# Second node pass: the products one step behind the feature copy, another order on ScalarE, four and eight slots

## What was changed

On TensorE the products go from lag 3 to lag 4, so that they use a transposed copy of the step before. ScalarE's order in a step was norm, copy, own_h, apply, scales, row_scale; it is now own_h, copy, apply, norm, scales, row_scale, and own_h, norm and scales have one lag more, as have the stages behind them on the other engines. The buffers x, x3, y and the factors have four slots for three, h has four for two, rec has eight for six, and the waits for free slots look back further by as much.

```diff
-        x, x3, y = sb("x", [P, 3, K4, D]), sb("x3", [P, 3, K4, D]), sb("y", [P, 3, K4, D])
-        rec = sb("rec", [P, 6, K4, 2 * HALF])
-        xT, h, square = sb("xT", [P, 2, 2, ROWS]), sb("h", [P, 2, K4, D]), sb("square", [P, K4, D])
+        x, x3, y = (sb(n, [P, 4, K4, D]) for n in ("x", "x3", "y"))
+        rec = sb("rec", [P, 8, K4, 2 * HALF])
+        xT, h, square = sb("xT", [P, 2, 2, ROWS]), sb("h", [P, 4, K4, D]), sb("square", [P, K4, D])
...
+        stage = lambda lag, fn: (lag, NG, 1, 0, fn)
...
-            skewed(sp, NG, [(0, load), (5, lambda t: store(t, c.x2_dram, rec, 6, "prod_read", sent2, 2)),
-                            (8, lambda t: store(t, c.x3_dram, x3, 3, "x3_done", sent3)),
-                            (9, lambda t: store(t, c.out, y, 3, "y_done", senty))], 6)
+            weave(sp, [stage(0, load), stage(6, lambda t: store(t, c.x2_dram, rec, 8, "prod_read", sent2, 2)),
+                       stage(9, lambda t: store(t, c.x3_dram, x3, 4, "x3_done", sent3)),
+                       stage(10, lambda t: store(t, c.out, y, 4, "y_done", senty))])
...
-                if not t.early(3):
-                    dve.wait_ge(sent3[v], 16 * t.turn(3))
-                    dve.wait_ge(s("y_done"), t.g - 2)
+                if not t.early(4):
+                    dve.wait_ge(sent3[v], 16 * t.turn(4))
+                    dve.wait_ge(s("y_done"), t.g - 3)
...
-            roots = [(lag, lambda t, fn=fn, n=n: fn(t, n)) for n in range(3) for lag, fn in ((6, n_root), (7, b_root), (2, a_root))]
-            skewed(dve, NG, roots + [(6, sum_up), (2, shift), (1, measure), (7, out)], 6)
+            roots = [(lag, lambda t, fn=fn, n=n: fn(t, n)) for n in range(3) for lag, fn in ((7, n_root), (8, b_root), (2, a_root))]
+            weave(dve, [stage(lag, fn) for lag, fn in roots + [(7, sum_up), (2, shift), (1, measure), (8, out)]])
...
-            skewed(pool, NG, [(4, positive), (8, twice)], 6)
+            weave(pool, [stage(5, positive), stage(9, twice)])
...
-            skewed(act, NG, [(5, norm), (3, copy), (4, own_h), (2, apply), (6, scales),
-                             (1, lambda t: row_scale(act, c, mv[:, 0, t.slot(2)], rs[:, t.slot(2), :], s, "a", t.g))], 6)
+            weave(act, [stage(5, own_h), stage(3, copy), stage(2, apply), stage(6, norm), stage(7, scales),
+                        stage(1, lambda t: row_scale(act, c, mv[:, 0, t.slot(2)], rs[:, t.slot(2), :], s, "a", t.g))])
...
-            skewed(pe, NG, [(3, product), (2, turn_x)], 6)
+            weave(pe, [stage(4, product), stage(2, turn_x)])
```

More of the change, by code:

```diff
@@ L1601, in node_pass_two @@
         sb = lambda n, shape, dt=F32: c.sb("n2_" + n, shape, dt, ctx=ctx)
-        x, x3, y = sb("x", [P, 3, K4, D]), sb("x3", [P, 3, K4, D]), sb("y", [P, 3, K4, D])
-        rec = sb("rec", [P, 6, K4, 2 * HALF])
-        xT, h, square = sb("xT", [P, 2, 2, ROWS]), sb("h", [P, 2, K4, D]), sb("square", [P, K4, D])
+        x, x3, y = (sb(n, [P, 4, K4, D]) for n in ("x", "x3", "y"))
+        rec = sb("rec", [P, 8, K4, 2 * HALF])
+        xT, h, square = sb("xT", [P, 2, 2, ROWS]), sb("h", [P, 4, K4, D]), sb("square", [P, K4, D])
         stats, mv, rs = sb("stats", [P, 2, K4, 6]), sb("mv", [P, 2, 2, K4, 2]), sb("rs", [P, 2, K4])
-        log, fac = sb("log", [P, 3, 2, K4]), sb("fac", [P, 3, 3, K4])
+        log, fac = sb("log", [P, 4, 2, K4]), sb("fac", [P, 4, 3, K4])
         ss, rn, guarded, off = (sb(n, [P, 2, K4]) for n in ("ss", "rn", "guarded", "off"))
@@ L1611, in node_pass_two @@
         s = signals(c, "n2_")
-        sent2 = [s(f"sent2_{u}") for u in range(6)]
-        loaded, sent3, senty = ([s(f"{n}{u}") for u in range(3)] for n in ("loaded", "sent3_", "senty"))
-        x2 = lambda t: rec[:, t.slot(6), :, 0:D]
+        sent2 = [s(f"sent2_{u}") for u in range(8)]
+        loaded, sent3, senty = ([s(f"{n}{u}") for u in range(4)] for n in ("loaded", "sent3_", "senty"))
+        x2 = lambda t: rec[:, t.slot(8), :, 0:D]
+        stage = lambda lag, fn: (lag, NG, 1, 0, fn)
         block = ctx.enter_context(nc.Block())
@@ L1619, in load @@
             def load(t):
-                if not t.early(3):
-                    sp.wait_ge(s("x2"), t.g - 2)
-                sp.dma_start(x[:, t.slot(3), :, :], node_rows(c.a_dram, t.g)).then_inc(loaded[t.slot(3)], 16)
+                if not t.early(4):
+                    sp.wait_ge(s("x2"), t.g - 3)
+                sp.dma_start(x[:, t.slot(4), :, :], node_rows(c.a_dram, t.g)).then_inc(loaded[t.slot(4)], 16)
             def store(t, dram, buf, slots, done, sent, per=1):
@@ L1630, in _ @@
             sp.wait_ge(s("padded"), 1)
-            skewed(sp, NG, [(0, load), (5, lambda t: store(t, c.x2_dram, rec, 6, "prod_read", sent2, 2)),
-                            (8, lambda t: store(t, c.x3_dram, x3, 3, "x3_done", sent3)),
-                            (9, lambda t: store(t, c.out, y, 3, "y_done", senty))], 6)
[L1634 to L1638, removed]
+            weave(sp, [stage(0, load), stage(6, lambda t: store(t, c.x2_dram, rec, 8, "prod_read", sent2, 2)),
+                       stage(9, lambda t: store(t, c.x3_dram, x3, 4, "x3_done", sent3)),
+                       stage(10, lambda t: store(t, c.out, y, 4, "y_done", senty))])
+            for u in range(8):
+                sp.wait_ge(sent2[u], 16 * len(range(u, NG, 8)))
+            for u in range(4):
+                sp.wait_ge(sent3[u], 16 * len(range(u, NG, 4)))
+                sp.wait_ge(senty[u], 16 * len(range(u, NG, 4)))
         @block.vector
@@ L1642, in sum_up @@
             def sum_up(t):
-                v = t.slot(3)
+                v = t.slot(4)
                 dve.wait_ge(s("n_newton"), 3 * t.g + 3)
-                if not t.early(3):
-                    dve.wait_ge(sent3[v], 16 * t.turn(3))
-                    dve.wait_ge(s("y_done"), t.g - 2)
+                if not t.early(4):
+                    dve.wait_ge(sent3[v], 16 * t.turn(4))
+                    dve.wait_ge(s("y_done"), t.g - 3)
                 for k in range(K4):
-                    last = dve.scalar_tensor_tensor(out=x3[:, v, k, :], in0=h[:, t.slot(2), k, :], scalar=rn[:, t.slot(2), k:k + 1],
+                    last = dve.scalar_tensor_tensor(out=x3[:, v, k, :], in0=h[:, v, k, :], scalar=rn[:, t.slot(2), k:k + 1],
                                                     in1=x2(t)[:, k, :], op0=ALU.mult, op1=ALU.add)
@@ L1655, in measure @@
             def measure(t):
-                dve.wait_ge(loaded[t.slot(3)], 16 * (t.turn(3) + 1))
-                row_stats(dve, x[:, t.slot(3)], stats[:, 0], mv[:, 0, t.slot(2)], s, "a", t.g)
+                dve.wait_ge(loaded[t.slot(4)], 16 * (t.turn(4) + 1))
+                row_stats(dve, x[:, t.slot(4)], stats[:, 0], mv[:, 0, t.slot(2)], s, "a", t.g)
             def out(t):
                 dve.wait_ge(s("b_newton"), 3 * t.g + 3)
-                row_apply(dve, x3[:, t.slot(3)], x3[:, t.slot(3)], mv[:, 1, t.slot(2)], fac[:, t.slot(3), 0, :], s, "b", t.g,
+                row_apply(dve, x3[:, t.slot(4)], x3[:, t.slot(4)], mv[:, 1, t.slot(2)], fac[:, t.slot(4), 0, :], s, "b", t.g,
                           "x3_done")
@@ L1677, in b_root @@
                     dve.wait_ge(s("b_scale"), t.g + 1)
-                newton_part(dve, n, *variance_root(fac[:, t.slot(3), 0, :], mv[:, 1, t.slot(2)], work[:, 1, :]), s("b_newton"), t.g)
+                newton_part(dve, n, *variance_root(fac[:, t.slot(4), 0, :], mv[:, 1, t.slot(2)], work[:, 1, :]), s("b_newton"), t.g)
             def n_root(t, n):
@@ L1692, in twice @@
                 pool.wait_ge(s("x3_done"), t.g + 1)
-                if not t.early(3):
-                    pool.wait_ge(senty[t.slot(3)], 16 * t.turn(3))
+                if not t.early(4):
+                    pool.wait_ge(senty[t.slot(4)], 16 * t.turn(4))
                 pool.sem_inc(s("held"), 1)
                 for k in range(K4):
-                    last = pool.tensor_scalar(y[:, t.slot(3), k, :], x3[:, t.slot(3), k, :], fac[:, t.slot(3), 1, k:k + 1],
-                                              fac[:, t.slot(3), 2, k:k + 1], ALU.mult, ALU.mult)
+                    last = pool.tensor_scalar(y[:, t.slot(4), k, :], x3[:, t.slot(4), k, :], fac[:, t.slot(4), 1, k:k + 1],
+                                              fac[:, t.slot(4), 2, k:k + 1], ALU.mult, ALU.mult)
                 last.then_inc(s("y_done"), 1)
             def positive(t):
-                u = t.slot(2)
+                u = t.slot(4)
                 pool.wait_ge(s("prod_read"), 2 * t.g + 2)
-                if not t.early(2):
-                    pool.wait_ge(s("z"), t.g - 1)
+                if not t.early(4):
+                    pool.wait_ge(s("z"), t.g - 3)
                     pool.sem_inc(s("held"), 1)
-                    pool.wait_ge(s("squared"), t.g - 1)
+                    pool.wait_ge(s("squared"), t.g - 3)
                 pool.sem_inc(s("held"), 1)
```

(22 more changed lines are left out.)

## What the kernel has to compute

```python
def _layernorm(x, axis=-1, eps=1e-05):
    m = jnp.mean(x, axis=axis, keepdims=True)
    v = jnp.var(x, axis=axis, keepdims=True)
    return (x - m) / jnp.sqrt(v + eps)

# attention layer, with self loops
h = (x @ W).reshape(N, HEADS, OUT_CH)
a_src = jnp.einsum('nhc,hc->nh', h, att_src)
a_dst = jnp.einsum('nhc,hc->nh', h, att_dst)
...
out = jax.nn.relu(out.reshape(N, HEADS * OUT_CH) + bias)
norm = jnp.sqrt(jnp.sum(out * out, axis=-1, keepdims=True))
out = out / jnp.maximum(norm, 1e-12)

# the program: four graph layers, each with a residual and a layer norm
x = _layernorm(x + _L0_gnn_ref(x, ...), axis=-1)
x = _layernorm(x + _L1_gnn_ref(x, ...), axis=-1)
x = _layernorm(x + _L2_gnn_ref(x, ...), axis=-1)     # the attention layer above
x = _layernorm(x + _L3_gnn_ref(x, ...), axis=-1)
```

## Baseline

| what | value |
| --- | --- |
| time, median of 3 | 7177.87 us |
| profiled execution: time, span | 7185.78 us, 7184.1 us |
| granted TensorE clock over the span | 0.72 |
| products of the second node pass, first and last start | 4340.0 and 5310.0 us |
| 4800 to 5000 us: TensorE busy, clock | 166.02 us, 0.77 |
| 4800 to 5000 us: VectorE, ScalarE, GpSimd busy | 172.72, 156.69, 102.31 us |
| 4800 to 5000 us: DMA share, rate | 0.73, 267 GB/s |

### Profiler output for the unedited kernel

How to read it: one execution, slowest core, us unless ns; L and a number is a source line. 1 busy time by engine, 2 the same in 40 slices (tenths; PEclk the granted TensorE clock), 3 DMA queues, 4 the chain that set the end, 5 groups by cost and what they waited for, 6 DMA issues and landing times. The chain is left out here.

```text
span 7184.1 us, 80900 instructions
## 1 busy us (share of the span) xinstructions
PE 4322.7 (60%) x16448; PEld 2791.0 (39%) x16448; DVE 4466.1 (62%) x14945; ACT 2944.9 (41%) x7709; POOL 4583.4 (64%) x4328
## 2 busy tenths in 40 slices
PE   4469783327677764334532227888857666667886
PEld 3346452215555552222321114555534333324443
DVE  7768775644555553223433336888868878857776
ACT  1145463322222222333522226777743444434443
POOL 3666364537777776776668883555556666567775
PEclk8689886558888886656655557777765555588886
DMA  2443347764333332446967765777764444333332
GB/s 76 122 74 66 84 127 199 249 171 119 96 100 100 102 92 81 131 132 155 225 172 166 174 152 195 268 270 267 266 228 127 125 123 122 93 97 109 108 107 70
DMA packets 775165, 1030.92 MB, mean 144 GB/s; under 512 B 364530, under 2 KB 568339, under 8 KB 762370
## 3 DMA queue, kind: packets, MB, share of 16 engines
q1 hardware_dynamic: 582050, 647.85, 29.4%
q0 software_dynamic: 192864, 380.39, 20.7%
HBM read 571.44 MB, written 480.58 MB: 146 GB/s over the span
## 5 line engine op out<-in xcount | busy, mean ns | idle before, releaser
L1464 PE MATMUL l_acc<-l_x,l_same 128*128 128x256 f32 x1200 | 532.6, 621 | 965.8 <-DMA l_x<-h_rows,l_at 601.4
L1464 PEld LDWEIGHTS l_acc<-l_x,l_same 128*128 128x128 f32 x1200 | 360.4, 315 | 1138.0 <-issue 469.8
L1783 PE MATMUL n_prod<-wg,n_xT 128*128 128x264 f32 x1568 | 641.1, 548 | 0.0
L1708 POOL TENSOR_SCALAR n_h<-n_rec 128x1024 f32<-128x1024 f32 x98 | 278.3, 2840 | 504.6 <-ACT n_rec L1732 504.6
L766 PE MATMUL so_rank<-so_hot,ltri 128*128 128x256 bf16 x800 | 271.2, 339 | 464.2 <-DVE so_hot L664 458.8
L1538 DVE TENSOR_SCALAR l_same<-l_keys,s_key,s_w 128x128 f32<-128x128 f32 x600 | 171.3, 369 | 607.8 <-DMA l_keys<-s_keys 567.1
L1391 POOL DMA_INDIRECT l_x<-h_rows,l_at x400 | 411.5, 1029 | 160.5 <-issue 117.7
L558 DVE BATCH_NORM_STATS2 n_stats<-n_x 128x6 f32<-128x256 f32 x1176 | 412.9, 414 | 40.7 <-DMA n_x<-a_rows 32.9
L1546 DVE SCALAR_TENSOR_TENSOR l_square<-l_total 128x256 f32<-128x256 f32 x600 | 220.4, 423 | 316.7 <-ACT l_total L1508 316.7
L1783 PEld LDWEIGHTS n_prod<-wg,n_xT 128*128 128x128 f32 x1568 | 360.8, 254 | 117.3 <-issue 34.5
L1508 ACT ACTIVATE l_total<-l_acc 128x1024 f32<-128x1024 f32 x150 | 152.8, 1019 | 539.8 <-PE l_acc L1464 539.2
(11 more groups left out here) (413 smaller groups left out, 14478.1 us busy)
## 6 DMA issues: line engine op xcount, KB each, us to landing
x_rows<-n_rec SPq DMA_DIRECT2D x98, 1056.0 KB
h_rows<-l_h SPq DMA_DIRECT2D x100, 512.0 KB, 3.8
l_old<-h_rows SPq DMA_DIRECT2D x100, 512.0 KB
n_x<-x_in SPq DMA_DIRECT2D x98, 512.0 KB, 5.4
a_rows<-n_y SPq DMA_DIRECT2D x98, 512.0 KB, 4.7
n_x<-a_rows SPq DMA_DIRECT2D x98, 512.0 KB, 4.2
x_rows<-n_x SPq DMA_DIRECT2D x98, 512.0 KB
out<-n_y SPq DMA_DIRECT2D x98, 512.0 KB, 6.0
```

The source lines that it names most:

```text
L1464: last = pe.matmul(acc[:, t.slot(3), k, :], same[:, t.slot(4), k, :], x[:, t.slot(4), k, :], start=True, stop=True)
L1708: pool.tensor_scalar(h[:, u, :, :], rec[:, t.slot(6), :, HALF:HALF + D], 0.0, None, ALU.max).then_inc(s("relu"), 1)
L1783: last = pe.matmul(prod[:, k, 0:HALF], xT[:, u, f, k * P:(k + 1) * P], c.wg[:, f, :], start=False, stop=(f == 1))
```

## A guess before measuring

The prediction took a loop between VectorE and ScalarE to bound the changed kernel: 4.4 + 3.3 + 2.7 + 0.2 = 10.6 us, 10.9 with relu. Over 98 groups, 98 x 1.0 = 98 us more gave 7278 us, range 7220 to 7315.

## On the chip

Run time went up by 1.8%.

| kernel | median, us | runs | ratio to the kernel before, 95% interval |
| --- | --- | --- | --- |
| before | 7181.16 | 4 | |
| changed | 7312.84 | 4 | 1.0184 (1.0161 to 1.0206) |

The changed kernel is slower by 7312.84 - 7181.16 = 131.7 us. The change touches the second node pass alone, and the time is there. From the clearing of the padding that opens the pass to the last start of `y`, the pass took 5332.0 - 4327.4 = 1004.6 us before and 5455.2 - 4316.0 = 1139.2 us after, in the two profiled executions: 134.6 us more. The spans of these two differ by less, 7299.6 - 7184.1 = 115.5 us, because what lies ahead of and behind the pass, where nothing was changed, took 19.1 us less in the second.

A forecast was written before the change was run, and what follows sets the result against it.

The forecast's parts named there:

- the round trip between TensorE and ScalarE: In the pass before: TensorE idle 1.7 us per group until ScalarE had copied transposed rows and products; said to bound it.
- the wait for a slot of `y`: On VectorE in the pass before: said to lose 0.75 us per group, a wait the change removes.
- The loop's length: VectorE and ScalarE, changed kernel: root to shift 4.4, apply to row_scale 3.3, norm 2.7, handovers 0.2, together 10.6 us.
- relu beside the sum: GpSimd's relu falling beside VectorE's sum in the changed kernel: 0.2 to 0.4 us added, giving 10.9 us per group.
- the fill: Start of the pass: one more lag was said to add nearly a step.
- The other side: Roots rarely wait for row_scale, so the pass falls to VectorE's 8.7 to 9 us: 7090 us; chance of faster 0.09.

## Looking back

### Why the prediction was right in its mechanism and low in its size

**The main cause.** The kernel became slower because norm, 2.7 us of ScalarE's work per group, was moved behind apply. VectorE cannot begin a step's roots before ScalarE has ended its own step, and ScalarE cannot apply before VectorE has made the shift, which stands behind roots, sum and statistics. Whatever ScalarE does between apply and the end of its step therefore lengthens this loop by its full time, and the pass grows by as much as the loop exceeds what bounded it before, 9.9 us per group. The changed kernel took 7312.84 us against 7181.16; with norm alone moved back to the head of the step it took 7087.58 us, 100 us less than the kernel before beside it (7187.67); and in the kernel before, the move of norm alone cost 58.7 us. The pace in the middle of the pass follows: 9.9 us per group before, 11.5 changed, 8.9 with norm ahead, 10.6 with the order alone.

**What bounded the pass before.** The prediction named the round trip between TensorE and ScalarE, and that stands: with the slots alone the ratio is 0.9995 (0.9984 to 1.0007), though the wait for a slot of `y` is gone, and TensorE and ScalarE still wait for each other, 1.7 and 1.8 us per group. Counting that wait among the losses the change removes was harmless, but by itself it was worth nothing. The longer lag, with the product copies ahead of the feature copy, is worth about 97 us (7184.28 us with the slots alone, 7087.58 us with these two added and norm left at the head); norm's new place took it all back and more. The lags and that order were not run apart, and the granted TensorE clock rose between these two kernels, from 0.77 to 0.84 in the middle of the pass, so how the 97 us divide is not shown.

**The loop's length.** Without relu it was put at 10.6 us, 6.0 of them on ScalarE. With relu held back until the sum is done, the changed kernel ran at 10.6 us per group in the middle of the pass. ScalarE's part was 5.89 us in the turn read from the changed kernel, against 6.0, and the handovers 0.15.

**The step that was too small: relu beside the sum.** The prediction added 0.2 to 0.4 us for it, an estimate from a mean of 480 ns per sum instruction. But with two slots of `h`, relu had to wait for the sum of two groups earlier, so the 480 ns held no overlap with it at all. In the changed kernel the product copies stand at the head of ScalarE's step and no slot holds relu back, so it starts just as the sum begins. In the turn read, the four sum instructions took 2.46 us then instead of 1.67, and the shift, which has fallen beside GpSimd's next work, 0.39 instead of 0.15: 1.03 us. On average over 4500 to 5200 us it was 0.92 us per group, not 0.3. Putting the old wait back took the time from a ratio of 1.0184 to 1.0055, about 93 us; the 45 us left, 7232.78 against 7187.67, are what the longer loop costs without the slow sum, with the gain of the lags taken off. The slow sum takes both the slots and the new order: with norm ahead of the product copies the same slots stayed, relu started after the sum in the turn read, the sum took 483 ns on average and the kernel was the fastest of all, at 7087.58 us. That a slow sum is dear only inside the loop has one run for it: with the slots alone, where the round trip bounds the pass, the sum took 544 ns, 0.26 us more per group, and the time did not change.

**The ends of the pass.** The prediction spoke of nearly a step more for the fill, which would be about 10 us, but its total of 7278 us is 7178 + 98 and only 2 us more. The first squares did start later after the opening, 32.5 us against 27.8. But the ends as a whole cost nothing: the starts of relu show where the 134.6 us lie, first before, then changed.

```profile
L1708 POOL TENSOR_SCALAR n_h<-n_rec x98: 2759/2805/3002, 4352.4 to 5311.4; 128x1024 f32<-128x1024 f32 x98
```
```profile
L1709 POOL TENSOR_SCALAR n_h<-n_rec x98: 2761/2852/3021, 4339.8 to 5433.0; 128x1024 f32<-128x1024 f32 x98
```

From the first relu to the last are 97 steps, 959.0 us before and 1093.2 us after: 134.2 us, 1.4 us per step. The growth of 1.6 us per group is that of the middle alone; 98 times it would be 157 us and would have passed the range's upper end. The first 19 relus of the changed kernel started within 194.0 us, 10.8 us apart, and the 22 behind 5200 us within 229.9 us, 10.9 us apart. Why the ends turn faster than the middle stays open. The measured 7312.84 us lie 2 us inside the predicted range, 7220 to 7315 us, by this offset, which the prediction did not name: that is luck.

**The other side.** The chance kept for engines running ahead of the loop did not come about: VectorE waited at its first root in 60 of some 61 groups. The 7090 us named for it are what the kernel took with norm back at the head of the step, 7087.58 us, at 8.9 us per group; VectorE was then busy for 630.37 of 700 us, 8.0 us per group, where the prediction put its own work at 8.7 to 9 us.

### What to carry to other kernels

For engines that hand over in a fixed order, sum the work between each handover and the next over both engines before reordering: a stage that is harmless at the head of a step, where its engine would have waited anyway, lengthens the loop by its full time once it stands between a result and the last stage that the other engine needs. Let such work go where the engine's idle time is, here ahead of the wait for the shift. Before giving a buffer more slots, ask which wait the few slots forced and what it kept apart: here it kept a GpSimd instruction off the critical sum once the product copies had moved to the head of the step, and one wait restored was worth 93 us.

### What the runs showed of the hardware

**One sum instruction is held, not all.** The timeline gives the two single starts beside relu, which ran from 4810.60 to 4813.37 us in the changed kernel (VectorE alone, two narrow windows):

```profile
4810.65 1.26 DVE L1650 SCALAR_TENSOR_TENSOR n_x<-n_h,n_rn,n_rec 128x256 f32<-128x256 f32 x1
```
```profile
4812.24 0.47 DVE L1650 SCALAR_TENSOR_TENSOR n_x<-n_h,n_rn,n_rec 128x256 f32<-128x256 f32 x1
```

The instruction that starts with relu takes 1.26 us instead of 0.48; the last, inside relu's span as well, takes its usual 0.47. The cost is 0.78 us once in this overlap, and the average agrees, 4 x (673 - 480) ns = 0.77 us per group. Beside the `twice` instructions, a quarter of relu's size each, the sum's longest was 718 ns (the slots alone), so the hold is not of one size. An instruction with one input tensor can be held or not. VectorE's statistics are not: with relu held until the sum is done they run beside relu, and their longest of 528 was 429 ns, against 430 before. VectorE's `out`, a `tensor_scalar` with one input tensor, is: it ran beside relu in the kernel before, its longest 1230 ns.

```profile
L609 DVE TENSOR_SCALAR n_x<-n_x,n_mv,n_fac x284: 378/409/1230, 4502.6 to 5198.9; 128x256 f32<-128x256 f32 x142
```
```profile
L558 DVE BATCH_NORM_STATS2 n_stats<-n_x x528: 407/409/429, 4503.3 to 5195.7; 128x6 f32<-128x256 f32 x176
```

The Trainium skill, in SBUF — State Buffer, section "SBUF: two separate sides", says that a VectorE instruction with two SBUF inputs contends with a GpSimd instruction that reads SBUF, and that whichever starts first blocks the other for its whole length. The trace agrees that such an instruction is hit; it shows a hold of 0.78 us where the GpSimd instruction's recorded span is 2.77 us, and the measurement decides, with the caution that recorded spans on GpSimd are rough.

**Where the hold falls matters.** In the kernel before, holds of this kind fell on `out`, mean 623 ns; in the changed kernel `out` took 400 ns on average and the sum was held. VectorE's busy time over the whole program hardly moved (4466.1 to 4455.7 us), while the time rose by 131.7 us: the hold had gone from a stage outside the loop to one inside it.

**The clock rose with the pace.** From 4500 to 5200 us the granted TensorE clock averaged 0.77 in the kernel before, with TensorE busy 580.35 us and 71 groups done. It was 0.77 in the changed kernel too, with 515.67 us busy and 61 groups. With norm ahead it averaged 0.84, TensorE was busy 572.65 us and did 79 groups. Since no experiment changed the clock alone, what raised it stays open; TensorE's work went from about 8.2 to 7.3 us per group with it.
